# Summing the nine groups of products of a head with one strided reduce on DVE

## The chip, the cores and the metric

The kernel runs on one core of a Trainium2 chip. The metric is device time in microseconds, the median over runs. Engines: TensorE (PE) multiplies matrices, VectorE (DVE) and GpSimd (POOL) work element by element, ScalarE (ACT) applies functions and copies, SyncE (SP) issues DMAs.

## The reference, cut to what matters

Two blocks follow each other, for 16 batches of 128 channels by 256 positions, all in float32. The first is the one that the change touches:

```python
# k = v = ctx, q = layernorm(x); 16 heads of 8 channels
kv  = einsum('bhil,bhjl->bijhl', k, v)           # 8 x 8 products of channels, per head and position
y   = causal convolution of kv with ssm_kernel[h] along l
out = y + kv * D[h]
out = einsum('bijhl,bhil->bjhl', out, q)         # sum over i of out[i, j] * q[i]
x   = x + out
```

The second is a mixture of 8 experts: normalisation, a router that takes the best 2 of 8, `gelu(x W1 + b1) W2 + b2` for every expert, weighted by the router and added to x.

The product of channels i and j is symmetric, so the kernel convolves 40 of the 64 products: 5 distances d = 0..4 (ND) by 8 channels (DH). Each output channel j is then a sum of nine terms: five products "far" (distance d), and mirrored ones of distances 1 to 3, laid out in four more groups of eight with zeros in the gaps.

## The kernel before, in words

The 16 batches are worked in four groups (G = 4) of four (GB). Positions lie on the 128 partitions, in two chunks (NC), so a head has CB = 8 columns (2 chunks by 4 batches) of 40 products. Two heads are a step; a group has 8 steps.

For each step, POOL's `pairs` (L914) forms the products of keys `kv`, 640 elements per partition. TensorE's `convolve` (L300, L301) multiplies them by a Toeplitz matrix, head by head, into one of two PSUM banks `y_ps`; the bank is free when DVE has read it (`z_ok`). DVE's `times_q` (L640, L647) multiplies by the queries into a row of `z`, which has 72 words per column: nine groups of eight. Four adds then sum the groups: DVE adds the upper 32 words to the lower 32 for both heads at once (L657, 512 elements), then 16 to 16 (L657, 256), and POOL in `folds` adds 8 to 8 (L921) and last the ninth group (L927), into `o_sb`. DVE's adds of a step are issued one head at a time, each behind the `times_q` of the step that follows; `attend_rest` issues the last step's.

When all of a group is in `o_sb` (`o_ok`), TensorE transposes it (`attention_T`, L367), DVE adds it to x (`residual`, L677), and the second normalisation begins (L610 to L618 on DVE, L895 and L897 on POOL, L503 on ACT), then transposes (L376), the split into a high and a low part (`lows`, L787), logits and router (L703 to L749), the experts' first product (`up`, into `m1_ps`), the weighing (`weigh`, L762), the split of the weighed values (`hh` on ACT, `hl` on POOL L932 and on DVE L768), and the second product (`down`, `outputs`).

The order on every engine is written out by hand, in one `iteration(t, prev, tail, nxt)` per engine: group t's steps 6 and 7, the attention's end and the router, steps 0 to 5 of group t+1, and the experts of group t-1. The first group's steps run before the loop with little beside them. Between steps 1 and 4 of group 1, DVE and POOL also split the weights: `w2l`, `b2r` (L774) on DVE, `w1l` (L974) on POOL. The loop has two iterations; the last group's rest follows. In every DVE iteration the order around the change is: attend 6, weigh 2 and 3, attend 7, attend_rest, weigh 4 and 5, attend 0 of the next group, residual, weigh 6, norm2, weigh 7, attend 1, four `low`, `lows`, attend 2 and 3, router, attend 4, weigh 0, attend 5, weigh 1.

Of the kernel before, what the change touches and what calls it, by code (L numbers as in the profile page):

```python
# [19 lines left out]
H, DH = 16, 8  # L20
E, I = 8, 128
P = 128
# [3 lines left out]
CB = NC * GB  # L26
TOK = GB * P
ND = DH // 2 + 1
NPAIR = ND * DH
W = DH + ND - 1  # L30
HS = 2
STEPS = H // HS
HALF = H // 2
RING = 4
ZW = 72
CR = P // 2
# [4 lines left out]
def block_kernel(nc, x, k_src, toep_src, d_src, wgate, w1, b1t, w2, b2, out):  # L41
# [7 lines left out]
    with ctx:  # L49
        def sb(name, shape, dt=F32):  # L50
            return ctx.enter_context(nc.sbuf_tensor(name, shape, dt))
# [4 lines left out]
        def sem(name):  # L56
            return ctx.enter_context(nc.semaphore(name))
# [26 lines left out]
        kv = sb("kv", [P, RING, HS, CB * NPAIR])  # L84
        z = sb("z", [P, RING, HS, CB, ZW])
        o_sb = sb("o_sb", [P, CB, HD])
# [82 lines left out]
        z_ok = sem("z_ok")  # L169
        fold1 = sem("fold1")  # L170
        fold2 = sem("fold2")
        fold3 = sem("fold3")
        o_ok = sem("o_ok")
# [34 lines left out]
        def after(eng, s, value):  # L208

            if not isinstance(value, int) or value > 0:  # L210
                eng.wait_ge(s, value)
# [58 lines left out]
        def _(pe):  # L270
# [88 lines left out]
            def attention_T(g, nxt):  # L359

                pe.wait_ge(o_ok, (g + 1) * STEPS)
                for p in range(2):
                    if p == 0 and nxt:
                        pe.wait_ge(qx_ok[1], (g + 2) * NC)
                    for bb in range(2):
                        for c in range(NC):
                            t = nc.tensor.transpose(tr_ps[p][:, bb * L + c * P:bb * L + (c + 1) * P],  # L367
                                                    o_sb[:, c * GB + 2 * p + bb, :], ident[:])
                    t.then_inc(oT_ps, 1)
# [225 lines left out]
        def _(dve):  # L595
# [31 lines left out]
            def times_q(g, h):  # L627

                s, hh_ = h // HS, h % HS
                if h % HALF == 0:  # L630
                    dve.wait_ge(qx_ok[h // HALF], (g + 1) * NC)
                if hh_ == 0:
                    after(dve, o_ok, g * STEPS + s - RING + 1)
                dve.wait_ge(y_ok, g * H + h + 1)
# [3 lines left out]
                q_far = bass.AP(tensor=q.tensor, offset=q.offset, ap=[*q.ap[:2], [1, ND], [1, DH]])  # L638
                rows = z[:, s % RING, hh_, :, :]
                nc.vector.tensor_tensor(rows[:, :, 0:NPAIR].rearrange("p c (d i) -> p c d i", d=ND),  # L640
# [7 lines left out]

            def fold(g, s, k):

                if k == 0:
                    dve.wait_ge(z_ok, g * H + (s + 1) * HS)
                else:
                    dve.wait_ge(fold1, g * STEPS + s + 1)
                n = 32 >> k
                zz = z[:, s % RING].rearrange("p h c w -> p (h c) w")
                nc.vector.tensor_tensor(zz[:, :, 0:n], zz[:, :, 0:n], zz[:, :, n:2 * n],  # L657
                                        ALU.add).then_inc((fold1, fold2)[k], 1)

            def attend(g, s):  # L660

                for k in range(HS):
                    times_q(g, s * HS + k)
                    if s:
                        fold(g, s - 1, k)

            def attend_rest(g):

                for k in range(2):
                    fold(g, STEPS - 1, k)  # L670

# [190 lines left out]

            nc.vector.memset(z[:, :, :, :, NPAIR:ZW], 0.0)
            nc.vector.memset(comb2[:], 0.0)
# [26 lines left out]
        def _(pool):  # L891
# [23 lines left out]

            def folds(g, s):

                zz = z[:, s % RING].rearrange("p h c w -> p (h c) w")
                n = g * STEPS + s + 1
                pool.wait_ge(fold2, n)  # L920
                nc.gpsimd.tensor_tensor(zz[:, :, 0:8], zz[:, :, 0:8], zz[:, :, 8:16], ALU.add).then_inc(fold3, 1)  # L921
                pool.wait_ge(fold3, n)
                if s == 0:
                    after(pool, oT_ps, g * 2)
                dst = o_sb[:, :, s * HS * DH:(s + 1) * HS * DH].rearrange("p c (h j) -> p h c j", h=HS)
                zh = z[:, s % RING]
                nc.gpsimd.tensor_tensor(dst, zh[:, :, :, 0:8], zh[:, :, :, 64:72], ALU.add).then_inc(o_ok, 1)  # L927

            def low(n, e):
# [15 lines left out]
            def iteration(t, prev, tail, nxt):  # L945
# [6 lines left out]
                if prev:  # L952
                    low(n, 0)
                    low(n, 1)
                if tail:
                    folds(t, 5)
                    folds(t, 6)
                    folds(t, 7)
                    if nxt:
                        pairs(t + 1, 1)  # L960
                if prev:
# [6 lines left out]
                if nxt:  # L968
                    pairs(t + 1, 3)
                    folds(t + 1, 0)  # L970
                    pairs(t + 1, 4)
# [3 lines left out]
                if nxt:  # L975
                    folds(t + 1, 1)
                    pairs(t + 1, 5)
# [3 lines left out]
                if nxt:  # L981
                    folds(t + 1, 2)
                    pairs(t + 1, 6)
                    folds(t + 1, 3)
                    pairs(t + 1, 7)
                    folds(t + 1, 4)

# [64 lines left out]
```

## Time and profile before

| | |
|---|---|
| device time, median of 3 runs | 239.29 us (238.87 to 240.34) |
| span of the profiled execution, first to last instruction | 237.1 us |
| profiled execution's own time | not listed apart from the three runs; their median is 2.2 us above the span |
| busy: TensorE / DVE / POOL / ACT | 204.3 / 187.9 / 129.5 / 87.1 us |
| granted TensorE clock, mean | 0.978 |
| chain of waits, by engine | PE 43%, DVE 36%, issue 9%, POOL 6% |

The busy times overlap, so they do not add up to the span. The granted clock is given as a share of 2.4 GHz. DMA is busy mainly in the first 50 us, for the inputs and weights.

### The profile page before, as it was taken

Reading aid. Unit: us, or ns where it says so; the run is one execution under the profiler, and the core shown is the slowest. Engines: PE = TensorE matmul, PEld = TensorE weight load, DVE = VectorE, ACT = ScalarE, POOL = GpSimd, SP = SyncE. Lnnn points to the kernel's source line nnn. Section 1 sums busy time; section 2 is a strip of 40 time slices with the busy share of each in tenths; the row PEclk is TensorE's granted clock in tenths of the full one; section 3 lists DMA queues with packets and bytes.
Section 4 is the critical chain, followed back from the end, with each engine's and each line's share of the span. In section 5 each row is a group of like instructions: output and inputs, shape, how many; then the busy total and the mean of one; then the engine's idle time right before and its main releaser. Section 6 shows DMA issues by size and latency. Waiting matters only on the chain.

```text
span 237.1 us, 3509 instructions
## 1 busy us (share of the span) xinstructions
PE 204.3 (86%) x1048; PEld 154.6 (65%) x1048; DVE 187.9 (79%) x466; ACT 87.1 (37%) x160; POOL 129.5 (55%) x153
## 2 busy tenths in 40 slices
PE   0197666494989999989999999899999999999995
PEld 0074445262856568959766679688776797866784
DVE  5889998999888998998949989998479873723711
ACT  2270603130244374622243574141444363355500
POOL 6884887697545787625435994546345620307000
PEclk9999999959799999999999999999999999999999
DMA  6999120020002000000140000001000000100011
GB/s 226 373 347 292 38 66 0 3 68 0 0 0 66 6 0 0 3 0 24 66 133 0 0 0 0 0 1 65 25 0 0 0 4 22 44 22 3 0 44 44
DMA packets 9900, 11.77 MB, mean 50 GB/s; under 512 B 1120, under 2 KB 8352, under 8 KB 9888
## 3 DMA queue, kind: packets, MB, share of 16 engines
q1 hardware_dynamic: 9360, 11.10, 14.4%
q10 hardware_dynamic: 528, 0.52, 0.7%
q8 instruction: 6, 0.10, 0.2%
q14 instruction: 6, 0.05, 0.1%
HBM read 9.52 MB, written 2.10 MB: 49 GB/s over the span
## 4 chain that ended last, share of the span: by engine, by line
PE 43%; DVE 36%; issue 9%; POOL 6%; ACT 3%; DMA 2%; DVEq 1%; ACTq 0%; POOLq 0%
DVE z L657 10%; PE m_ps L274 6%; DVE z L640 5%; PE m_ps L275 5%; PE m_ps L276 5%; PE y_ps L300 4%; DVE z L647 4%; DVE st L610 4%; PE ob_ps L331 3%; POOL z L921 2%; DVE xl L787 2%; PE y_ps L301 2%; PE tr_ps L274 2%; PE ob_ps L274 2%; PE tr_ps L367 2%
## 5 line engine op out<-in xcount | busy, mean ns | idle before, releaser
L300 PE MATMUL y_ps<-kv,toep 128*128 128x320 f32 x128 | 51.1, 483 | 8.9 <-DVE z L647 7.8
L657 DVE TENSOR_TENSOR z<-z 128x512 f32<-128x512 f32 x64 | 50.1, 788 | 0.1
L921 POOL TENSOR_TENSOR z<-z 128x128 f32<-128x128 f32 x32 | 19.8, 620 | 42.8 <-DVE z L657 42.8
L914 POOL TENSOR_TENSOR kv<-kx 128x640 f32<-128x640 f32 x32 | 41.8, 1309 | 0.0
L762 DVE TENSOR_TENSOR hw<-hg,ob_ps 128x512 f32<-128x512 f32 x32 | 21.2, 680 | 17.2 <-PE ob_ps L331 15.0
L526 ACT ACTIVATE hg<-m_ps,b_sb 128x512 f32<-128x512 f32 x32 | 21.9, 696 | 32.9 <-PE m_ps L276 32.9
L640 DVE TENSOR_TENSOR z<-y_ps,qx 128x320 f32<-128x320 f32 x64 | 30.8, 481 | 4.0 <-PE y_ps L301 3.2
L301 PEld LDWEIGHTS y_ps<-kv,toep 128*128 128x128 f32 x128 | 26.0, 203 | 11.6 <-issue 2.4
L300 PEld LDWEIGHTS y_ps<-kv,toep 128*128 128x128 f32 x128 | 21.8, 202 | 16.7 <-issue 7.6
L532 ACT CAST hh<-hw 128x512 fp32r<-128x512 f32 x32 | 19.6, 627 | 28.5 <-DVE hw L762 28.4
L301 PE MATMUL y_ps<-kv,toep 128*128 128x160 f32 x128 | 29.2, 311 | 0.0
L274 PE MATMUL m_ps<-xh,w1h 128*128 128x512 f32 x64 | 27.6, 432 | 0.0
L932 POOL TENSOR_TENSOR hl<-hw,hh 128x512 fp32r<-128x512 f32 x16 | 21.0, 1330 | 7.8 <-ACT hh L532 7.8
L276 PE MATMUL m_ps<-xh,w1l 128*128 128x512 f32 x64 | 25.3, 395 | 0.0
L275 PE MATMUL m_ps<-xl,w1h 128*128 128x512 f32 x64 | 25.2, 394 | 0.0
L503 ACT ACTIVATE xn<-x_sb,sh,rs 128x256 f32<-128x256 f32 (+1 forms) x32 | 16.6, 590 | 16.3 <-POOL sh L897 16.0
L647 DVE TENSOR_TENSOR z<-y_ps,qx 128x192 f32<-128x192 f32 x64 | 22.0, 343 | 0.0
L927 POOL TENSOR_TENSOR o_sb<-z 128x128 f32<-128x128 f32 x32 | 19.0, 592 | 2.7 <-POOL z L921 0.3
L895 POOL TENSOR_TENSOR rs<-mo,half 128x4 f32<-128x4 f32 x8 | 8.8, 1103 | 13.5 <-DVE mo L618 13.5
L274 PE MATMUL m_ps<-w2h,hh 128*128 128x256 f32 x48 | 14.6, 304 | 1.5 <-DVE hl L768 1.5
L274 PEld LDWEIGHTS m_ps<-xh,w1h 128*128 128x128 f32 x64 | 12.0, 188 | 5.8 <-issue 3.5
L285 PE MATMUL tr_ps<-ident,xn 128*128 128x128 f32 x32 | 5.2, 314 | 11.1 <-ACT xn L503 11.1
(124 smaller groups left out, 409.1 us busy)
## 6 DMA issues: line engine op xcount, KB each, us to landing
kx<-k SPq DMA_DIRECT2D x8, 384.0 KB, 3.1
toep<-ssm SPq DMA_DIRECT2D x4, 512.0 KB, 8.5
out<-x_sb SPq DMA_DIRECT2D x16, 128.0 KB, 1.7
x_sb<-x SPq DMA_DIRECT2D x1, 1024.0 KB, 12.7
hw<-w SPq DMA_DIRECT2D x2, 512.0 KB, 11.5
hg<-w SPq DMA_DIRECT2D x1, 1024.0 KB, 5.2
x_sb<-x ACTq DMA_DIRECT2D x1, 512.0 KB, 4.0
x_sb<-x SPq DMA_DIRECT2D x1, 512.0 KB, 7.3
```

The lines of the kernel that those rows point to most:

```text
L274: nc.tensor.matmul(o, ah, bh, start=start, stop=False)
L275: nc.tensor.matmul(o, ah, bl, start=False, stop=False)
L276: return nc.tensor.matmul(o, al, bh, start=False, stop=stop)
L300: nc.tensor.matmul(yp[:, 0:2 * n], toep[:, h, 0:P], k, start=True, stop=False)
L301: nc.tensor.matmul(yp[:, n:2 * n], toep[:, h, P:2 * P], k[:, 0:n], start=False, stop=True).then_inc(y_ok, 1)
L526: nc.scalar.activation(hg[:, e % RING, :], m1_ps[e % 2][:], ACT.Gelu, bias=b1_sb[:, e:e + 1], scale=1.0).then_inc(gelu_ok, 1)
L640: nc.vector.tensor_tensor(rows[:, :, 0:NPAIR].rearrange("p c (d i) -> p c d i", d=ND), yv, q_far, ALU.mult)
L647: nc.vector.tensor_tensor(mirror, yv[:, :, 1:ND - 1, :], q_near, ALU.mult).then_inc(z_ok, 1)
L657: nc.vector.tensor_tensor(zz[:, :, 0:n], zz[:, :, 0:n], zz[:, :, n:2 * n], ALU.add).then_inc((fold1, fold2)[k], 1)
L762: nc.vector.tensor_tensor(hw[:, e % RING, :], hg[:, e % RING, :], ob_ps[e % 2][:], ALU.mult).then_inc(hw_ok, 1)
L914: nc.gpsimd.tensor_tensor(dst, near, far, ALU.mult).then_inc(kv_ok, 1)
L921: nc.gpsimd.tensor_tensor(zz[:, :, 0:8], zz[:, :, 0:8], zz[:, :, 8:16], ALU.add).then_inc(fold3, 1)
```

## The change

The four adds of a step become two reduces on DVE, one for each head. `fold(g, h)` views a head's 72 words per column as 9 groups by 8 and sums along the groups' axis, straight into `o_sb`; it stands behind `times_q` of the head that follows. POOL's `folds` are gone, and with them the semaphores fold1 to fold3. `o_ok` counts heads in place of steps, and the wait for the transposes of the group before (`oT_ps`), which stood on POOL, now stands on DVE ahead of a group's first fold. That fold is in `attend(t + 1, 0)`, ahead of `residual(t)`. The buffer `z` holds 4 heads in place of 4 steps.

```diff
-ZW = 72
+ZR = 4
+NG = 9
+ZW = NG * DH
...
-        z = sb("z", [P, RING, HS, CB, ZW])
+        z = sb("z", [P, ZR, CB, ZW])
...
-                pe.wait_ge(o_ok, (g + 1) * STEPS)
+                pe.wait_ge(o_ok, (g + 1) * H)
...
-                if hh_ == 0:
-                    after(dve, o_ok, g * STEPS + s - RING + 1)
+                after(dve, o_ok, g * H + h - ZR + 1)
...
-            def fold(g, s, k):
-
-                if k == 0:
-                    dve.wait_ge(z_ok, g * H + (s + 1) * HS)
-                else:
-                    dve.wait_ge(fold1, g * STEPS + s + 1)
-                n = 32 >> k
-                zz = z[:, s % RING].rearrange("p h c w -> p (h c) w")
-                nc.vector.tensor_tensor(zz[:, :, 0:n], zz[:, :, 0:n], zz[:, :, n:2 * n],
-                                        ALU.add).then_inc((fold1, fold2)[k], 1)
+            def fold(g, h):
+
+                dve.wait_ge(z_ok, g * H + h + 1)
+                if h == 0:
+                    after(dve, oT_ps, g * 2)
+                terms = z[:, h % ZR].rearrange("p c (n j) -> p c j n", n=NG)
+                nc.vector.reduce_sum(o_sb[:, :, h * DH:(h + 1) * DH], terms, AX).then_inc(o_ok, 1)
 
             def attend(g, s):
 
-                for k in range(HS):
-                    times_q(g, s * HS + k)
-                    if s:
-                        fold(g, s - 1, k)
+                for h in range(s * HS, (s + 1) * HS):
+                    times_q(g, h)
+                    if h:
+                        fold(g, h - 1)
 
             def attend_rest(g):
 
-                for k in range(2):
-                    fold(g, STEPS - 1, k)
+                fold(g, H - 1)
...
-            nc.vector.memset(z[:, :, :, :, NPAIR:ZW], 0.0)
+            nc.vector.memset(z[:, :, :, NPAIR:ZW], 0.0)
...
-            def folds(g, s):
...
```

On POOL the eight calls of `folds` in an iteration are taken out; the order of the rest stays.

## Rows read from the trace of the kernel before

**Rows 1.** The page's busy table: busy us (share of span) xinstructions.
```profile
PE 204.3 (86%) x1048; PEld 154.6 (65%) x1048; DVE 187.9 (79%) x466; ACT 87.1 (37%) x160; POOL 129.5 (55%) x153
```

**Rows 2.** Groups by form, DVE: xcount | busy us, mean ns | idle before.
```profile
L657 DVE TENSOR_TENSOR z<-z 128x512 f32<-128x512 f32 x32 | 28.6, 894 | 0.0
L657 DVE TENSOR_TENSOR z<-z 128x256 f32<-128x256 f32 x32 | 21.8, 682 | 0.1
...
L722 DVE TENSOR_REDUCE lsum<-lexp 128x4 f32<-128x32 f32 x4 | 0.7, 176 | 0.0
```

**Rows 3.** Groups by form, POOL: the two adds of the folds.
```profile
L921 POOL TENSOR_TENSOR z<-z 128x128 f32<-128x128 f32 x32 | 19.8, 620 | 42.8 <-DVE z L657 42.8
L927 POOL TENSOR_TENSOR o_sb<-z 128x128 f32<-128x128 f32 x32 | 19.0, 592 | 2.7 <-POOL z L921 0.3
```

**Rows 4.** Timeline, DVE, first group: start us, duration us, then the instruction.
```profile
16.84 1.47 DVE L781 TENSOR_TENSOR toep<-toep,hg 128x512 f32<-128x512 f32 x1
...
26.64 0.48 DVE L640 TENSOR_TENSOR z<-y_ps,qx 128x320 f32<-128x320 f32 x1
...
27.31 0.68 DVE L657 TENSOR_TENSOR z<-z 128x512 f32<-128x512 f32 x1
27.91 0.48 DVE L640 TENSOR_TENSOR z<-y_ps,qx 128x320 f32<-128x320 f32 x1
...
28.57 1.23 DVE L657 TENSOR_TENSOR z<-z 128x256 f32<-128x256 f32 x1
...
41.41 1.28 DVE L677 TENSOR_TENSOR x_sb<-x_sb,tr_ps 128x512 f32<-128x512 f32 x2 [0.68 <-PE tr_ps L367]
...
45.06 0.49 DVE L640 TENSOR_TENSOR z<-y_ps,qx 128x320 f32<-128x320 f32 x1
```

**Rows 5.** Timeline, POOL: a product of keys, and the large subtraction.
```profile
28.27 1.25 POOL L914 TENSOR_TENSOR kv<-kx 128x640 f32<-128x640 f32 x1
...
52.32 4.71 POOL L974 TENSOR_TENSOR w1l<-hw,w1h 128x2048 fp32r<-128x2048 f32 x1
```

**Rows 6.** Timeline, DVE, group 1 from 51 to 62 us.
```profile
51.53 1.10 DVE L774 TENSOR_TENSOR b2r<-b_sb,b2r 32x256 fp32r<-32x256 f32 x1
...
53.33 4.24 DVE L657 TENSOR_TENSOR z<-z 128x512 f32<-128x512 f32 x1
...
61.57 0.18 DVE L703 TENSOR_REDUCE lmax<-tr_ps 128x4 f32<-128x32 f32 x1
```

**Rows 7.** Windows: stretch, length; busy PE, PEld, DVE, ACT, POOL; granted clock; DMA.
```profile
88.63:138.63 50.00, 48.21 (x262) 37.62 (x262) 43.92 (x116) 20.55 (x40) 28.96 (x35) 1.00 0.09 27
45.00:50.00 5.00, 2.79 (x10) 1.99 (x11) 5.00 (x9) 2.88 (x6) 4.33 (x4) 0.64 0.20 58
```

**Rows 8.** Waits, 80 to 180 us: total us, times, longest.
```profile
PE m_ps L274 <- DVE hl L768: 1.5, 2, 0.7
...
PE ob_ps L331 <- DVE hw L762: 0.8, 2, 0.4
```

**Rows 9.** Timeline, DVE, the first loop iteration.
```profile
95.46 1.74 DVE L657 TENSOR_TENSOR z<-z 128x512 f32<-128x512 f32 x1
...
98.12 4.06 DVE L768 TENSOR_TENSOR hl<-hw,hh 128x512 fp32r<-128x512 f32 x4
...
121.76 0.69 DVE L762 TENSOR_TENSOR hw<-hg,ob_ps 128x512 f32<-128x512 f32 x1 [2.84 <-PE ob_ps L331]
...
130.19 0.96 DVE L657 TENSOR_TENSOR z<-z 128x256 f32<-128x256 f32 x1
131.08 1.27 DVE L762 TENSOR_TENSOR hw<-hg,ob_ps 128x512 f32<-128x512 f32 x2
...
136.36 1.27 DVE L762 TENSOR_TENSOR hw<-hg,ob_ps 128x512 f32<-128x512 f32 x2
```

**Rows 10.** Timeline, DVE and POOL, the last group's steps 6 and 7.
```profile
176.67 0.49 DVE L640 TENSOR_TENSOR z<-y_ps,qx 128x320 f32<-128x320 f32 x1 [0.77 <-PE y_ps L301]
...
185.07 0.45 POOL L927 TENSOR_TENSOR o_sb<-z 128x128 f32<-128x128 f32 x1
```

More of the change, by code:

```diff
@@ L169, in block_kernel @@
         z_ok = sem("z_ok")
-        fold1 = sem("fold1")
-        fold2 = sem("fold2")
-        fold3 = sem("fold3")
         o_ok = sem("o_ok")
@@ L627, in times_q @@
             def times_q(g, h):
-                s, hh_ = h // HS, h % HS
                 if h % HALF == 0:
                     dve.wait_ge(qx_ok[h // HALF], (g + 1) * NC)
-                if hh_ == 0:
-                    after(dve, o_ok, g * STEPS + s - RING + 1)
+                after(dve, o_ok, g * H + h - ZR + 1)
                 dve.wait_ge(y_ok, g * H + h + 1)
@@ L638, in times_q @@
                 q_far = bass.AP(tensor=q.tensor, offset=q.offset, ap=[*q.ap[:2], [1, ND], [1, DH]])
-                rows = z[:, s % RING, hh_, :, :]
+                rows = z[:, h % ZR, :, :]
                 nc.vector.tensor_tensor(rows[:, :, 0:NPAIR].rearrange("p c (d i) -> p c d i", d=ND),
@@ L914, in pairs @@
                 nc.gpsimd.tensor_tensor(dst, near, far, ALU.mult).then_inc(kv_ok, 1)
-            def folds(g, s):
[L918 to L927, printed above, removed]
             def low(n, e):
@@ L954, in iteration @@
                     low(n, 1)
[L955 to L960, printed above, removed]
+                if tail and nxt:
+                    pairs(t + 1, 1)
                 if prev:
@@ L969, in iteration @@
                     pairs(t + 1, 3)
-                    folds(t + 1, 0)
                     pairs(t + 1, 4)
@@ L975, in iteration @@
                 if nxt:
-                    folds(t + 1, 1)
                     pairs(t + 1, 5)
@@ L981, in iteration @@
                 if nxt:
-                    folds(t + 1, 2)
                     pairs(t + 1, 6)
-                    folds(t + 1, 3)
                     pairs(t + 1, 7)
-                    folds(t + 1, 4)
             nc.gpsimd.memset(half[:], -0.5)
```

## The prediction

> **What bounds the kernel now.** I read the busy table first: TensorE is busy for 86% of the span and DVE for 79% [rows 1], so neither is free everywhere and the stages have to be looked at one by one. The groups by form then price what is exchanged. The 32 first adds and 32 second adds of DVE (L657) take 28.6 and 21.8 us, at means of 894 and 682 ns; POOL's two adds take 19.8 and 19.0 us [rows 2, 3].
>
> The timelines show three regimes. In the **first group** DVE alone sets the pace. The two multiplies of a head start 0.67 us before the add behind them (26.64 to 27.31), the add of 512 takes 0.60 us from start to start (27.31 to 27.91), and the add of 256 that follows lasts 1.23 us [rows 4], because POOL's 1.25 us product of keys (L914), begun at 28.27, ends at 29.52 [rows 5]. Both read two operands from SBUF, and the later one waits until the other is done. Around **52 to 62 us** the same wait is at its dearest: one add of 512 lasts 4.24 us, until POOL's 4.71 us subtraction is over [rows 5, 6]. The **loop** is TensorE's: 48.21 of 50.00 us from one attention transpose to the next, DVE 43.92, POOL 28.96 [rows 7]. What is left to DVE there is short: in two iterations TensorE waits twice for `hl` (1.5 us together) and twice for `hw` (0.8 us) [rows 8], and DVE itself has one idle stretch, 2.84 us before 121.76 [rows 9].
>
> **What is removed and added.** Per head pair (a step), DVE loses an add of 512 and one of 256, POOL loses two adds of 128. DVE gains two reduces, one per head, of 8 x 8 sums over 9 terms: 576 elements read, 64 written. POOL's 39 us go, but POOL is busy 55% [rows 1] and its queue is early nearly everywhere, so this in itself pays only at the end of a group. The halved clearing of `z` lies ahead of the first input's arrival; it costs nothing, and nothing if that cover went, since it gets shorter.
>
> **The price of one reduce** is the disputed term. Call it r, from start to start. The low end: DVE's reduce of 32 elements lasts 176 ns [rows 2] and its add of 512 0.68 us [rows 4], so 1.05 ns an element; 576 elements then last 0.75 us, and 0.08 of it overlaps what follows (27.31 + 0.68 against 27.91), so r = 0.67. The high end: no DVE row reads single words at a hop. Every large one reads words side by side, eight or more, while this reduce steps 8 words (32 bytes) between any two terms. The slowest rate per element in the trace is POOL's 4.71 us for 2048, 2.30 ns [rows 5], which gives 1.39. In front of neither end stands a reason that excludes it: the small reduce has its terms side by side, the slow row is another engine's. The low row is nearer in engine, but its access is the very thing that changes, so I take the middle, **r = 1.03** (1.67 ns an element).
>
> The Trainium skill, "Vector Engine (DVE) Microarchitecture Reference", section on the rate slope and the access granule, speaks against the change: a DVE port streams at full rate only through runs of two or more adjacent 4-byte words; for a source hopping every element it measured 1.73 ns an element, for some small steps 2.50. No row here can show it. By 1.73 the sum below would end at 254, by 2.50 at 276.
>
> **The sum, stage by stage**, for r = 0.67 / 1.03 / 1.39. A step's adds cost 0.60 + 0.33 = 0.93 us when nothing holds them (256 elements by the rate above last 0.41, less the 0.08).
>
> (a) First group, to the residual at 41.41. The third head starts at 18.31, where the diagonal's add of 16.84 ends [rows 4]. 14 heads of 0.67 + r follow, the last reduce (r + 0.07, its wait for its own product now being bare), two multiplies of the next group's first two heads (1.33), and one reduce more: the change puts `fold(g, 0)` of the next group ahead of the residual, behind a wait for both attention transposes. Those end within the two multiplies. 29.0 + 16r: 39.8 / 45.5 / 51.3. At the two dearer prices the first reduce also pushes the diagonal's add behind a POOL product, about 1.2. Against 41.41: **-1.7 / +5.3 / +11.1**.
>
> (b) 45.06 to 61.57. The 4.24 us stall does not vanish with the add that suffers it. The `b2r` subtraction in front, now 1.10 us at 51.53 [rows 6], has two SBUF inputs too; POOL, with no folds in its queue, begins its 4.71 us subtraction behind `w2l` rather than at 52.32 and ends it at about 55.6 (56.0 at the high price) instead of 57.03. `b2r` is held until then, 0.3 us follow, then four heads of 0.67 + r. The router's maximum comes at 61.2 / 62.7 / 64.5: **-0.3 / +1.1 / +2.9**.
>
> (c) The half iteration up to the weighing at 131.08, which TensorE awaits. Steps 5 and 6 start at TensorE's pace; they have four reduces in place of 1.86 us of adds and 0.55 us of waiting for POOL (the add at 130.19 lasts 0.96 [rows 9]). 4r - 2.41 is 0.3 / 1.7 / 3.15, and it comes twice: **+0.6 / +3.4 / +6.3**.
>
> (d) The other half, from there to `hl` and `xl`. Between the end of the two weighings (132.28) and the next ones (136.36) lie 4.08 us, 1.34 of multiplies and 2.74 of adds; three reduces and the bare wait take 3r + 0.07. The reduce ahead of the residual adds r. Step 1 has 2r for 0.93 and a wait of 1.07 (1.74 at 95.46). The four `low` subtractions at 98.12 take 4.06 where four adds of that form unheld take 2.4 [rows 4, 9]; without POOL's folds I give them half of the difference back, 0.8. Together 6r - 5.5: 0.7 at the middle, 2.9 at the top, and at the low end the gain stops at the 0.7 us that TensorE waits for `hl`. Twice: **-1.4 / +1.4 / +5.7**.
>
> (e) Last group. From 176.67 two steps, two weighings and the last reduce make 180.6 + 5r, against POOL's last add ending at 185.52 [rows 10]; step 5 before it adds 2r - 0.93 less the 0.77 idle. **-1.0 / +0.6 / +3.1**, the low one cut from -1.6 because TensorE is nearly full behind it.
>
> The router's chain, and attend(4) behind it, cost nothing in the loop at the middle price: 2 x 1.03 - 0.93 = 1.1 us against 2.84 idle. If that idle were gone it would be 1.1 an iteration. Last, the clock: 45 to 50 us, behind a TensorE pause, was granted 0.64 [rows 7]. Longer pauses in the first 60 us can bring more such stretches; I put 1.5 us for it in the two slower cases.
>
> Sums: -3.8 / +13.3 / +30.6 us on the profiled execution's span of 237.1. The median of the three runs, 239.29, is 2.2 us above that span; I take the 2.2 as what lies around it and keep it: 235.5 / **252.6** / 269.9.
>
> **The rivals.** *Single words at no extra price* (r = 0.67). For it: every DVE row fits one rate, whatever its outer pattern, and the small reduces cost what adds cost. Against it: all those rows have neighbours. It ends on the other side, at 235.5, because the reduce has only one SBUF input and is not held by POOL, whose holds make the adds' means 894 and 682 instead of 680 and about 410. It decides below r = 0.76, 1.20 ns an element, in the first group, where DVE sets the pace. The Trainium skill's "SBUF — State Buffer", section on who interferes with whom, says that a reduce never contends with GpSimd; the small reduces agree, 176 ns in all four [rows 2], though none of them need have met POOL.
>
> *Twice an element's time or more* (r from 1.28 up to the bound). For it: the word next to the wanted one may be fetched and thrown away each time, 2 x 1.05 ns. DVE then runs out of its idle time in the loop as well, in (c) and (d). Between the middle and the top the sum rises by 48 us per us of r: 265 to 270.
>
> *Full rate, but held by POOL like the adds.* The hold at 28.57 is worth 0.8 us (1.23 for about 0.41). One per step, with 43 of the 64 reduces on the path (without the clock's term the sum rises by 15.6 us between the low and the middle price, over 0.36 us of r), makes 32 x 0.8 x 43/64 = 17 on 235.5: 253. Durations tell it from my forecast: 0.75 for most and near 1.5 for some. Against it: every lengthened DVE row here has two SBUF inputs.
>
> **Numbers.** Forecast (1.45 to 1.95 ns an element) 0.40, twice or more 0.27, full rate 0.28, held 0.05. A change of under 1% is what a measurement here can hardly tell from none. Full rate falls to faster by over 1% with 0.19 and within 1% with 0.08 (235.5 is 1.6% below the median, with terms of (b) and (d) able to take the gain away); everything else is slower, with the rest of full rate: 0.73. The range is 234 to 270: it leaves out the lower part of full rate, 0.07, and what lies above the bound, 0.11.
>
> **What would show it.** The reduce group's mean: 0.75 us at full rate, 1.11 in the forecast, 1.35 and up for the second rival. A head's cycle in the first group: 1.70 us, against 1.34 at full rate. The residual at 41.41 comes at 46.7; `b2r` is stretched to the end of POOL's big subtraction; the loop's period grows from 50.0 to 52.4, with TensorE waiting for `hw` over 1.5 us an iteration. I am wrong if the reduce's mean is off 1.11, or if its price is right and the loop's period does not move.

## The result, and the profile after

The changed kernel takes 257.43 us, median of four runs (255.1 to 258.89), against 239.81 for four runs of the kernel before beside them: a ratio of 1.074, with an interval of 1.068 to 1.080. The profiled execution took 258.19 us with a span of 256.5, which is 19.4 more than the span before. The ratios here and below compare fast runs alone; one run of `e4_warm` (260.62 us) and one of `e6b_split_before` (241.0) fell in a slow state with a lower clock and count in those medians, but not in the ratios.

From the page after: the busy table, the row of the granted clock (40 slices of 6.4 us, in tenths), and the chain that ended last by engine.
```profile
PE 213.3 (83%) x1048; PEld 158.0 (62%) x1048; DVE 214.3 (84%) x466; ACT 87.3 (34%) x160; POOL 91.2 (36%) x89
...
PEclk9997999957988977999999999999999999999999
...
DVE 42%; PE 36%; issue 13%; POOL 3%; ACT 3%; DMA 2%; DVEq 1%; ACTq 0%; POOLq 0%
```
Against [rows 1] POOL lost 38.3 us, as its 64 adds went, and DVE gained 26.4. DVE is now the busiest engine and the largest part of the chain.

The groups by form for the new reduce and `b2r` (xcount | busy us, mean ns | idle before), and then the reduce's line by itself (ns, minimum/median/maximum).
```profile
L652 DVE TENSOR_REDUCE o_sb<-z 128x64 f32<-128x576 f32 x64 | 77.1, 1210 | 0.5 <-PE tr_ps L366 0.4
...
L767 DVE TENSOR_TENSOR b2r<-b_sb,b2r 32x256 fp32r<-32x256 f32 x1 | 3.4, 3446 | 0.0
```
```profile
L652 DVE TENSOR_REDUCE o_sb<-z x64: 1157/1199/1323, 16.0 to 203.3; 128x64 f32<-128x576 f32 x64
```
64 reduces take 77.1 us where DVE's two adds took 28.6 + 21.8 [rows 2]: 26.7 us more, DVE's whole growth. The small spread matters too. The shortest and the longest differ by 0.17 us, in a kernel where an add of 0.68 us could last 4.24 [rows 6]: the reduce isn't held by POOL.

The timeline of DVE after: one head of the first group, the residual, the waits on POOL around 54 to 76 us, and the `low` subtractions.
```profile
28.76 0.47 DVE L637 TENSOR_TENSOR z<-y_ps,qx 128x320 f32<-128x320 f32 x1
...
29.42 1.18 DVE L652 TENSOR_REDUCE o_sb<-z 128x64 f32<-128x576 f32 x1
30.53 0.47 DVE L637 TENSOR_TENSOR z<-y_ps,qx 128x320 f32<-128x320 f32 x1
...
57.41 3.45 DVE L767 TENSOR_TENSOR b2r<-b_sb,b2r 32x256 fp32r<-32x256 f32 x1
...
67.94 0.18 DVE L696 TENSOR_REDUCE lmax<-tr_ps 128x4 f32<-128x32 f32 x1
...
72.31 1.14 DVE L733 TENSOR_SCALAR tden<-texp 128x4 f32<-128x4 f32 x1 [1.10 <-POOL texp L923]
...
113.14 3.00 DVE L761 TENSOR_TENSOR hl<-hw,hh 128x512 fp32r<-128x512 f32 x4
```
A head's cycle is 30.53 - 28.76 = 1.77 us, and a reduce takes 30.53 - 29.42 = 1.11 from start to start: that is r. It replaces the pattern of [rows 4].

The windows after (as in [rows 7]), and the window of before that answers to the first of them. The first two lines of after end at the second and the third residual; the last two are parts of the first line.
```profile
75.56:104.21 28.65, 25.81 (x92) 17.75 (x93) 24.24 (x50) 11.51 (x25) 9.87 (x9) 0.82 0.05 15
104.21:157.38 53.17, 50.08 (x263) 37.80 (x262) 51.10 (x115) 20.57 (x39) 19.13 (x18) 1.00 0.07 25
76.00:84.00 8.00, 8.00 (x29) 5.71 (x30) 6.94 (x13) 2.37 (x4) 0.00 (x0) 0.81 0.16 48
90.00:102.00 12.00, 10.84 (x35) 7.47 (x36) 9.25 (x16) 5.22 (x15) 7.72 (x7) 0.72 0.01 3
```
```profile
68.67:89.45 20.78, 19.68 (x88) 13.80 (x88) 19.06 (x49) 10.21 (x23) 13.54 (x18) 1.00 0.06 21
```
The full iteration, 104.21 to 157.38, grew from 50.00 to 53.17 us with the clock at its full 2.4 GHz in both. DVE's work in it rose from 43.9 to 51.1 us, which is 96% of it, and what DVE idles fell from 6.1 to 2.1: the loop, which was TensorE's, is now DVE's. In the first half iteration a second thing is at work: the clock fell to 0.82 of it, from 1.00 before.

By stages, each ending at the start of the instruction named (starts from the two timelines):

| stage, to | before | after | more | forecast |
|---|---|---|---|---|
| first residual | 41.41 | 46.43 | +5.0 | +5.3 |
| router's maximum | 20.16 | 21.51 | +1.35 | +1.1 |
| last sum of `comb` | 7.10 | 7.62 | +0.5 | 0 |
| second residual | 20.78 | 28.65 | +7.9 | +3.15 |
| third residual | 50.00 | 53.17 | +3.2 | +2.4 |
| fourth residual | 46.82 | 48.25 | +1.4 | -0.1 |
| end of span | 50.8 | 50.9 | +0.0 | 0 |
| clock | | | (above) | +1.5 |
| sum | 237.1 | 256.5 | **+19.4** | **+13.3** |

The forecast's column puts its terms where the stages end. A half iteration of (c) and (d) up to a residual is 1.7 + (4r - 2.67) = 3.15 at r = 1.03; step 1 and the `low` subtractions, 2r - 2.8 = -0.74, stand behind the residual.

### The profile page after: what moved, and what is told of

It is laid out like the page before. It is cut to its first block, busy times and chain, and to the rows that moved or that the text cites. A ratio compares the mean times of both kernels' runs of the same rounds, so it can differ in the third digit from the quotient of the medians.

```text
span 256.5 us, 3429 instructions
## 1 busy us (share of the span) xinstructions
PE 213.3 (83%) x1048; PEld 158.0 (62%) x1048; DVE 214.3 (84%) x466; ACT 87.3 (34%) x160; POOL 91.2 (36%) x89
## 4 chain that ended last, share of the span: by engine, by line
DVE 42%; PE 36%; issue 13%; POOL 3%; ACT 3%; DMA 2%; DVEq 1%; ACTq 0%; POOLq 0%
DVE o_sb L652 12%; PE m_ps L273 6%; DVE z L637 5%; DVE z L644 5%; PE m_ps L274 5%; PE m_ps L275 5%; DVE st L609 4%; PE ob_ps L330 3%; DVE hw L755 3%; PE y_ps L299 2%; DVE hl L761 2%; DVE xl L780 2%; DVE x_sb L670 2%; PE ob_ps L273 2%; DMA x_sb<-x 2%
## 5 line engine op out<-in xcount | busy, mean ns | idle before, releaser
L652 DVE TENSOR_REDUCE o_sb<-z 128x64 f32<-128x576 f32 x64 | 77.1, 1210 | 0.5 <-PE tr_ps L366 0.4
L907 POOL TENSOR_TENSOR kv<-kx 128x640 f32<-128x640 f32 x32 | 40.2, 1272 | 10.5 <-PE y_ps L300 10.5
L273 PE MATMUL m_ps<-xh,w1h 128*128 128x512 f32 x64 | 29.0, 454 | 0.0
L912 POOL TENSOR_TENSOR hl<-hw,hh 128x512 fp32r<-128x512 f32 x16 | 20.3, 1284 | 20.3 <-ACT hh L531 20.3
L274 PE MATMUL m_ps<-xl,w1h 128*128 128x512 f32 x64 | 26.7, 417 | 0.0
L275 PE MATMUL m_ps<-xh,w1l 128*128 128x512 f32 x64 | 26.5, 414 | 0.0
L918 POOL TENSOR_TENSOR exp<-euler,second 128x4 f32<-128x4 f32 x4 | 4.0, 1010 | 43.8 <-DVE lrec L719 43.8
L273 PEld LDWEIGHTS m_ps<-xh,w1h 128*128 128x128 f32 x64 | 12.7, 198 | 6.2 <-issue 3.7
L330 PE MATMUL ob_ps<-cT,pickr 16*128 16x512 f32 x32 | 14.0, 477 | 1.8 <-DVE hw L755 1.8
L275 PEld LDWEIGHTS m_ps<-xh,w1l 128*128 128x128 f32 x64 | 12.9, 201 | 3.2
```

Of the source, the lines that this page charges most:

```text
L273: nc.tensor.matmul(o, ah, bh, start=start, stop=False)
L274: nc.tensor.matmul(o, ah, bl, start=False, stop=False)
L275: return nc.tensor.matmul(o, al, bh, start=False, stop=stop)
L330: nc.tensor.matmul(ob_ps[e % 2][:], pickr[:, e, :], cT[0:2 * E, :], start=True, stop=True).then_inc(cb_ok, 1)
L652: nc.vector.reduce_sum(o_sb[:, :, h * DH:(h + 1) * DH], terms, AX).then_inc(o_ok, 1)
L907: nc.gpsimd.tensor_tensor(dst, near, far, ALU.mult).then_inc(kv_ok, 1)
```

## The experiments

**Which step between words costs the time?** `e1_hops` keeps the changed kernel and lets each head's reduce read with a hop of its own. Nearly all heads then sum other words than the right ones, always 576 into 64 sums. `z` is twice as wide for it. Shown, abridged, is the form for heads whose neighbouring sums start one word apart (hops 8 to 16); the other hops are laid out so that 576 words are read once each.
```diff
-                terms = z[:, h % ZR].rearrange("p c (n j) -> p c j n", n=NG)
-                nc.vector.reduce_sum(o_sb[:, :, h * DH:(h + 1) * DH], terms, AX).then_inc(o_ok, 1)
+                terms = bass.AP(tensor=zr.tensor, offset=zr.offset,
+                                ap=[zr.ap[0], [2 * ZW, CB], [1, DH], [hop, NG]])   # hop = HOPS[h]
+                nc.vector.reduce_sum(dst, terms, AX).then_inc(o_ok, 1)
```


> One change: each head's reduce reads its nine words at another hop. Heads 0 to 15 read with hops of 8, 1, 9, 10, 11, 12, 13, 14, 15, 16, 16, 32, 64, 2, 4, 8 words, always 576 words into 64 sums (so other words than the right ones are summed, except for hop 8). Theory S (the price is that of single words at a hop): hop 1 lasts 0.75 us, 176 ns for 32 elements and 1.05 ns for each further one; every hop of 2 and more lasts longer, hop 8 the 1.20 us of the changed kernel's profile, and small hops may differ from large ones. Theory R (a reduce into 64 sums of nine costs 1.2 us whatever it reads, for instance some 7 ns for each sum): all sixteen last 1.16 to 1.32 us. Theory E (only some hops are dear, for instance even ones or multiples of 8): 9, 11, 13 and 15 come at 0.75 us. The time as a whole decides nothing.

The timeline of DVE, first group: the hops 8, 1 and 9, then the 64 and the 2 (start us, duration us).
```profile
16.29 1.20 DVE L676 TENSOR_REDUCE o_sb<-z 128x64 f32<-128x576 f32 x1
18.81 0.74 DVE L676 TENSOR_REDUCE o_sb<-z 128x64 f32<-128x576 f32 x1
20.14 1.17 DVE L676 TENSOR_REDUCE o_sb<-z 128x64 f32<-128x576 f32 x1
...
37.38 1.14 DVE L676 TENSOR_REDUCE o_sb<-z 128x64 f32<-128x576 f32 x1
39.10 0.75 DVE L676 TENSOR_REDUCE o_sb<-z 128x64 f32<-128x576 f32 x1
```
Side by side the 576 elements take 0.74 us, the rate of DVE's adds. From 9 to 64 words the hop costs 1.12 to 1.17 us, nearly whatever its size, and at 8 it costs 1.20. So the price belongs to the hop and not to the sum. Each of these durations is that of one reduce in the first group. At hop 2 the reduce lasts 0.75, as good as free, which S had not expected; R and E fall.

**Where does the price begin?** `e9_small_hops` is the same kernel with the list 8, 1, 2, 3, 4, 5, 6, 7, 8 and repeats.
```diff
+HOPS = [-8, -1, -2, -3, -4, -5, -6, -7, -8, 1, 2, 4, -2, -3, -4, -8]   # negative: the form of the diff above
```


> As the list of hops before, with small ones: heads 0 to 15 read their nine words at hops of 8, 1, 2, 3, 4, 5, 6, 7, 8, then 1, 2, 4 in the form that covers 576 words once, then 2, 3, 4, 8; in the first nine and the last four neighbouring sums start one word apart and share words (other words than the right ones are summed). The list before had 0.75 us for hops of 1 and 2 and 1.11 to 1.20 for 4 and more. Theory G (the port is fed in pieces of 16 bytes or of like size, and an access pays when it lands in another piece than the last): hop 3 lies between, near 1.0, hops 4 to 8 alike at 1.1 to 1.2. Rival T (a threshold between 2 and 4 words, all or nothing): hop 3 is 0.75 or 1.2, nothing between. The time as a whole decides nothing.

The timeline of DVE, hops 2, 3 and 4.
```profile
21.36 0.74 DVE L676 TENSOR_REDUCE o_sb<-z 128x64 f32<-128x576 f32 x1
22.68 0.96 DVE L676 TENSOR_REDUCE o_sb<-z 128x64 f32<-128x576 f32 x1
24.22 1.19 DVE L676 TENSOR_REDUCE o_sb<-z 128x64 f32<-128x576 f32 x1
```
The hops 1 to 8 last 0.74, 0.74, 0.96, 1.19, 1.22, 1.22, 1.21 and 1.21 us. Of the reads at hop 2 every second one lies in a new piece of 16 bytes, at hop 3 three of four, from hop 4 on all of them: free, half the price, the whole price. T falls, and the three prices are those of theory G. The repeats of 2 and 3 lasted 0.75 and 0.97, and hops of 1 and 2 in the other form 0.78. That it is pieces of 16 bytes is worked out from these prices alone: a run in which the same hop starts elsewhere in such a piece, which would test them directly, was not made.

**What is the hop worth in the whole kernel?** `e2_adjacent` lets every reduce read the nine words that lie side by side.
```diff
-                terms = z[:, h % ZR].rearrange("p c (n j) -> p c j n", n=NG)
+                terms = z[:, h % ZR].rearrange("p c (j n) -> p c j n", n=NG)
```


> The changed kernel with one edit: the reduce sums nine words that lie side by side (other words than the right ones), so it has the same count, queue and waits, and only the hop is gone. Theory S: the reduce lasts 0.75 us against 1.21, and the kernel takes what the prediction gave for the low price, 235.5 us, ratio to before 0.98 (0.97 to 0.995). The residual of the first group, at 46.4 in the changed kernel, is at about 39.8. Theory R (the reduce itself is slow): reduce 1.2 us, 257 us, ratio 1.07. Theory O (the order costs something, the first reduce ahead of the residual and the wait for the transposes): reduce 0.75 us but ratio over 1.00.

It took 237.58 us, a ratio of 0.990 (0.984 to 0.995) to the kernel before. The group by form, and one window:
```profile
L652 DVE TENSOR_REDUCE o_sb<-z 128x64 f32<-128x576 f32 x64 | 47.0, 740 | 0.9 <-PE tr_ps L366 0.9
```
```profile
66.60:80.00 13.40, 12.84 (x46) 8.73 (x46) 11.12 (x33) 4.26 (x7) 1.89 (x3) 0.87 0.11 31
```
257.4 - 237.6 = 20 us hang on the hop alone, with what it does to the clock: the reduces are shorter by 30.1 us together, and the gain is two thirds of that. The rest of the change, four adds and POOL's share exchanged for two reduces, is a small gain. The low sum of the prediction, 235.5, was missed by 2 us. Its first residual came at 39.24, its second at 90.02 against 89.45 before: the window shows a clock of 0.87 where the stretch of before has 1.00.

**Is it the reduce, or that DVE does all of the sum?** `e3_four_adds` is the kernel before with POOL's two adds moved to DVE.
```diff
+                if k == 3:
...
+                    nc.vector.tensor_tensor(dst, zh[:, :, :, 0:8], zh[:, :, :, 64:72], ALU.add).then_inc(o_ok, 1)
+                    return
...
                     if s:
-                        fold(g, s - 1, k)
+                        fold(g, s - 1, 2 * k)
+                        fold(g, s - 1, 2 * k + 1)
...
-                    folds(t, 5)
```


> The kernel before with POOL's two adds of a step moved to DVE behind its own two; POOL's folds are gone as in the changed kernel, no reduce. A step then costs DVE 0.60 + 0.33 + 2 x 0.20 = 1.33 us unheld, the same as two reduces at the low price, but each add can be held by POOL's products. Theory S: moving the work off POOL is not what hurts; without holds the sum is the low price's, 235.5, and one hold of 0.4 to 0.8 us a step on some of the 32 steps brings 238 to 246, ratio 0.99 to 1.03. Rival M (it is the move of all summing to DVE that costs, with whatever instructions): near the changed kernel, ratio 1.05 to 1.08.

It took 269.79 us, a ratio of 1.126 (1.119 to 1.133): slower than the change under study, and far above every expectation. Its groups by form on DVE:
```profile
L664 DVE TENSOR_TENSOR z<-z 128x512 f32<-128x512 f32 x32 | 27.1, 845 | 0.0
L664 DVE TENSOR_TENSOR z<-z 128x256 f32<-128x256 f32 x32 | 24.2, 758 | 1.1
L660 DVE TENSOR_TENSOR o_sb<-z 128x128 f32<-128x128 f32 x32 | 14.0, 438 | 1.1
L664 DVE TENSOR_TENSOR z<-z 128x128 f32<-128x128 f32 x32 | 13.3, 417 | 0.1
```
The four adds take 78.6 us, a little more than the 64 dear reduces (77.1). The adds of 128 last 0.27 to 0.29 us where nothing holds them, and 0.42 and 0.44 on average; single ones reach 1.24. Each of four adds with two SBUF inputs can be held behind a POOL product, and the reduce has only one such input. The expectation had named that hold and made it too small: one of 0.4 to 0.8 us on some of the 32 steps. Unheld, the four adds would take 32 x (0.68 + 0.41 + 0.28 + 0.29) = 53 us, so the holds came to 25 us, 0.8 us for every step. Its second residual came at 104.78, much as in the change, but the full iteration behind it took 58.1 us, against 53.2 in the change and 50.0 before. TensorE's clock was 0.91 of the full one over that iteration, so a part of the 8 us is the clock's; how much, no run here separates.

**What did the low clock cost?** `e4_warm` fills TensorE's pauses with products that nobody reads.
```diff
+            def warm(count):
+                for _ in range(count):
+                    nc.tensor.matmul(ob_ps[0][:, 0:P], ident[:], ident[:], start=True, stop=True)
...
+                    if isinstance(g, int) and (g == 0 or g == 1 and 1 <= s <= 4):
+                        warm(4)
                     after(pe, z_ok, g * H + h - 1)
...
+                if isinstance(n, int) and n == 0:
+                    warm(16)
                 pe.wait_ge(route, (n + 1) * ROUTE)
```


> The changed kernel with idle TensorE kept busy: four matmuls of 128x128 into an unused bank ahead of each head's wait for its y bank in the first group and in steps 1 to 4 of the second, and sixteen ahead of the first wait for the router's weights. In the changed kernel's profile the stretch from 75.6 to 104.2 us took 28.7 us at a granted clock of 0.82, against 20.8 us at 1.00 before, where the prediction had 1.7 us more. Theory C (five to six of those 7.9 us are the lower clock, brought on by TensorE's longer pauses): the granted clock stays at 1.00 for most of the span, the stretch falls to 22 to 25 us, the whole to 250 to 254, ratio 1.04 to 1.06. Rival L (DVE's lateness alone makes the stretch long, the clock only goes along with it): stretch within 1 us of 28.7, ratio 1.07 to 1.08, also where the clock is 1.00.

It took 257.37 us, a ratio of 1.071 (1.066 to 1.077). The window from its last sum of `comb` to its second residual:
```profile
78.25:103.20 24.95, 22.38 (x104) 15.73 (x104) 24.26 (x49) 11.51 (x25) 9.90 (x9) 1.00 0.06 17
```
The stretch took 24.95 us instead of 28.65, with the same 24.2 us of DVE work: the clock's part is 3.7 us, and the reduces' 24.95 - 20.78 = 4.2. The changed kernel's own trace agrees: in its next iteration, at a clock of 1.00, the same stretch takes 157.38 - 132.44 = 24.94 us. That is for the profiled execution. The four runs of the changed kernel took 255.1, 256.67, 258.19 and 258.89 us at mean clocks of 0.972, 0.960, 0.953 and 0.934, so the clock's part differs from run to run.

The total did not gain, because the filling itself stood in the way earlier: the first two heads waited 1.81 and 1.04 us for TensorE's products, the third started at 20.73 instead of 18.13, and the first residual came at 49.09 instead of 46.43.

**Is it the early wait for the attention's transposes?** `e5_first_late` moves the group's first reduce behind the third head's multiplies.
```diff
-                    if h:
+                    if h == 2:
+                        fold(g, 0)
+                    if h > 1:
                         fold(g, h - 1)
```


> The changed kernel with a group's first reduce moved from ahead of the residual to behind the first multiply of step 1, so that residual and normalisation no longer stand behind it. Theory D (a reduce ahead of the residual costs its length, as the prediction's (a) and (d) add it): residual of the first group at 45.3 in place of 46.4, and the first router maximum, at 67.9, earlier by as much; in all 1 to 3 us, ratio to before 1.062 to 1.070. Rival W (DVE's work is only reordered; what follows up to the router's maximum is DVE's own queue): residual 1.1 earlier, router maximum within 0.3 of 67.9, ratio unchanged at 1.07.

It took 257.6 us, a ratio of 1.074 (1.070 to 1.079), no different from the change. The first residual came at 46.32, where D and W both had it 1.1 us earlier. It could not tell: the edit also moves the first group's own first reduce. In the changed kernel that one ran at 16.00, ahead of the diagonal's add, and the third head started at 18.13; here it ran behind the third head's multiplies, which started at 18.07, and lengthened the chain by as much as was taken off its end. Nor does D or W describe what happened behind the residual (timeline of DVE):
```profile
54.62 3.73 DVE L769 TENSOR_TENSOR wgl<-wg_sb,wgh 128x16 fp32r<-128x16 f32 x1
58.28 3.40 DVE L769 TENSOR_TENSOR w2l<-hg,w2h 128x2048 fp32r<-128x2048 f32 x1
```
DVE's subtractions of the weights' low parts were now issued after POOL's `w1l` had begun. An instruction of 16 elements lasted 3.73 us, and the router's maximum came at 70.97, 3.0 later. The half iteration behind it was shorter by as much, 25.87 us from `comb` to the second residual instead of 28.65, and a full iteration took 52.59 us instead of 53.17. In all, moving the reduce bought nothing, and its own worth was not isolated.

**Does one long POOL instruction matter?** `e6a_split_after` cuts `w1l`, on POOL, into four, in the changed kernel, and `e6b_split_before` does so in the kernel before.
```diff
-                    nc.gpsimd.tensor_tensor(w1l[:], w1_raw, w1h[:].bitcast(F32), ALU.subtract).then_inc(w1l_ok, 1)
+                    for c in range(NC):
+                        for i in range(0, E, 4):
+                            part = slice(i, i + 4)
+                            nc.gpsimd.tensor_tensor(w1l[:, c, part], w1_raw[:, c, part], w1h[:, c, part].bitcast(F32),
+                                                    ALU.subtract).then_inc(w1l_ok, 1)
```


> The changed kernel with POOL's one subtraction of 2048 elements (w1l, 4.7 us unheld) cut into four of 512. Theory H (b2r, 3.45 us for 0.35 us of work, is held to the end of the POOL instruction in progress, and DVE gets its turn between two of them): b2r lasts at most 1.6 us, the first router maximum comes about 2 us earlier (66), the whole 1.5 to 2.5 us less, ratio 1.060 to 1.067. Rival Q (POOL keeps its turn over instructions that stand back to back, or something else stretches b2r): b2r stays at 3 us or more and the time at 257.

> The kernel before with the same cut of POOL's large subtraction into four. Theory H: the add of 512 that lasted 4.24 us takes at most 1.6, a few others up to 1.2 each as they meet the later parts, and the first router maximum moves from 61.6 to 59 to 60; the time falls by 1 to 2.5 us, ratio 0.990 to 0.996. Rival N (the parts hold four DVE adds in turn, and nothing is gained): ratio 1.00, router maximum at 61 to 62.

The timelines of DVE, first of the changed kernel with the cut, then of the kernel before with it:
```profile
57.33 1.42 DVE L767 TENSOR_TENSOR b2r<-b_sb,b2r 32x256 fp32r<-32x256 f32 x1
```
```profile
53.28 0.99 DVE L657 TENSOR_TENSOR z<-z 128x512 f32<-128x512 f32 x1
```
`b2r` lasts 1.42 us instead of 3.45, and the add of 512 lasts 0.99 instead of 4.24 [rows 6]. Theory H holds: the waiting engine gets its turn between two of POOL's instructions, though these stand back to back. The changed kernel went to 255.94 us, a ratio of 1.069 (1.064 to 1.074), its router's maximum 2.1 us earlier. The kernel before went to 238.4, a ratio of 0.994 (0.990 to 0.997): its maximum came 2.9 us earlier, and its second residual at 90.09, 0.6 later than without the cut. Timeline of TensorE and window:
```profile
66.98 0.66 PE L319 MATMUL tr_ps<-ident,comb 128*128 128x128 f32 x4 [3.65 <-DVE comb L749]
```
```profile
66.70:80.00 13.30, 13.02 (x42) 8.84 (x43) 9.51 (x30) 3.58 (x6) 4.05 (x6) 0.74 0.11 30
```
TensorE had paused for 3.65 us instead of 0.94, and the 13.3 us behind that ran at 0.74 of the clock. Up to the second residual of this execution the low clock had taken the gain back.

**Does the pause bring the low clock?** `e7_warm_once` is the changed kernel with 12 idle products ahead of the first wait for the router alone; `e8_split_warm` is the kernel before with these and the cut.
```diff
+                if isinstance(n, int) and n == 0:
+                    warm(12)
                 pe.wait_ge(route, (n + 1) * ROUTE)
```


> The changed kernel with twelve matmuls of 128x128 into an unused bank ahead of TensorE's one wait of 3.41 us for the router's weights (at 75.8), and nothing added elsewhere. With 4 such matmuls ahead of every early head as well, the first group's residual came 2.7 us later, and the stretch from the weights to the second residual fell from 28.7 to 25.0 us at a granted clock of 1.00. Theory C1 (the pause of 3.41 us brings on the lower clock of the stretch behind it): stretch about 25 us at a clock of 0.97 or more, first residual unmoved at 46.4, whole 253 to 254, ratio 1.055 to 1.06. Rival C2 (the lower clock there comes from the many short pauses of the first group and of steps 1 to 4, or from the stretch itself): clock there stays at 0.8 to 0.9, ratio 1.065 to 1.075.

> The kernel before with POOL's large subtraction in four parts, and twelve matmuls of 128x128 into an unused bank ahead of TensorE's first wait for the router's weights. With the split alone the router's maximum came 2.9 us earlier, but TensorE's pause there grew from 0.94 to 3.65 us, the stretch from the weights to the second residual from 20.8 to 23.4, and the granted clock from 66.7 to 80 was 0.74. Theory C1 (that pause brings on the lower clock of the 13 us behind it, and it eats the split's gain): clock there 0.97 or more, stretch 21 us, whole 235.5 to 236.5, ratio 0.980 to 0.986. Rival C2 (the stretch is long because something else is late, or the filling costs what it brings): ratio 0.99 to 1.00 as with the split alone.

`e8_split_warm` took **236.82 us**, a ratio of 0.987 (0.982 to 0.992): the fastest kernel of this study, ahead of the kernels before and after. Its interval and that of the cut alone (0.990 to 0.997) overlap a little, and the filling without the cut was not tried in the kernel before. TensorE's timeline and the window:
```profile
66.92 0.66 PE L326 MATMUL tr_ps<-ident,comb 128*128 128x128 f32 x4 [0.96 <-DVE comb L756]
```
```profile
66.70:80.00 13.30, 12.50 (x51) 8.46 (x51) 12.07 (x35) 4.56 (x8) 6.72 (x9) 1.00 0.11 31
```
The transposes start at the same time, the pause ahead of them is 0.96 us instead of 3.65, the clock is whole, and the second residual comes at 87.39 instead of 90.09. Theory C1 holds there: with the rest unchanged, filling the pause brings the clock back. In the changed kernel it did not carry over. `e7_warm_once` took 259.2 us, a ratio of 1.083 (1.077 to 1.089), with these windows:
```profile
76.00:84.00 8.00, 7.39 (x34) 5.16 (x33) 7.86 (x19) 2.37 (x4) 0.00 (x0) 1.00 0.16 52
90.00:102.00 12.00, 11.51 (x31) 8.02 (x32) 8.59 (x14) 4.29 (x11) 7.87 (x7) 0.57 0.00 1
```
The stretch that the products had warmed rose from 0.81 to 1.00, but the later one fell from 0.72 to 0.57, so that comb to second residual took 28.31 us against 28.65, at a mean clock of 0.82 as before the edit. C1's first stretch came as it said and its 25 us did not; C2's clock of 0.8 to 0.9 is what came, though C2 did not foresee that the low clock would only come later, nor a ratio above 1.075. Its profiled execution also had its first residual 1.3 us later, at 47.70, ahead of anything that was edited. DVE's timeline shows where: its first products came from TensorE 0.8 us later (the first reduce starts at 16.81 instead of 16.00), and the diagonal's add behind it lasted 1.56 us instead of 1.09. Why TensorE was later there no run shows.

What brings the low clock at 90 to 102 us stays open. TensorE's timeline after shows three short pauses at the start of that stretch, and the same three in the next iteration:
```profile
88.53 0.81 PE L299 MATMUL y_ps<-kv,toep 128*128 128x320 f32 x2 [1.01 <-DVE z L644]
...
92.00 0.49 PE L330 MATMUL ob_ps<-cT,pickr 16*128 16x512 f32 x1 [0.63 <-DVE hw L755]
...
144.78 0.81 PE L299 MATMUL y_ps<-kv,toep 128*128 128x320 f32 x2 [1.02 <-DVE z L644]
...
148.25 0.49 PE L330 MATMUL ob_ps<-cT,pickr 16*128 16x512 f32 x1 [0.64 <-DVE hw L755]
```
They are the same to 0.01 us, yet the clock of the second place is 1.00 throughout. The pauses at that place alone are therefore not the cause. The lines are the first and the last of the three. A long pause ahead of the router's weights is not enough by itself either: in `e3_four_adds` it was 3.01 us, and the 8 us behind it ran at 1.00, with 0.57 at 92 to 104 us. In `e1_hops` it was 0.96 us, the clock behind it 1.00, and at 88 to 100 us 0.72. After pauses of 3.00 to 3.65 us in the other runs the first 8 us ran at 0.50 to 0.80.

## Why the prediction was right, and where it was off

The forecast was 252.6 us and the median 257.43, inside the range, on the side forecast, and by the mechanism forecast: a price per hopping word between the two bounds. How near it came is in part luck: r = 1.03 was the middle of two bounds from unlike rows, and no row pointed to it. And the range, 234 to 270, is wide enough to hold the full-rate outcome as well. By the median the forecast fell 4.8 us short; the stages below are those of the profiled execution, where it is 19.4 - 13.3 = 6.1. Point by point:

- **The price.** Forecast r = 1.03, measured 1.11 (mean duration 1.21 us, forecast 1.11, and a head's cycle of 1.77 for 1.70). The step that was mis-sized is "I take the middle": the true price lies between the middle and the second rival's 1.28. The sum counts 16 + 4 + 8 + 12 + 7 = 47 of the 64 reduces in (a) to (e), so 0.08 us is 3.8 of the 6.1 us by which it fell short. (The prediction's 43 is the slope below the middle, where two gains are cut off; above the middle its own slope is 48.) In numbers of an element it is (1.11 - 0.067) / 576 = 1.81 ns by starts (the 0.067 is what r holds beside the elements, 0.67 less 576 x 1.05 ns), and (1.20 - 0.176) / 544 = 1.88 ns by durations, from the 32-element reduce of [rows 2] to this one. The Trainium skill's "Vector Engine (DVE) Microarchitecture Reference", rate slope and access granule, measured 1.73 for a hopping source and 2.50 for some small steps; the runs here lie near the first and show the second at none of the hops that were tried between 1 and 64. Its rule that only runs of two adjacent words go at full rate is not what the runs show: single words at hop 2 last 0.74 us, as adjacent ones do. Here the measurement decides.
- **The rival at full rate** was wrong about the price, and right about its worth: `e2_adjacent` gives the time below before that it named, within 2 us. **Held like the adds** was wrong: all 64 reduces lie within 1157 to 1323 ns. On this the Trainium skill's "SBUF — State Buffer", who interferes with whom, and the trace agree. **Twice or more** was wrong too, though the price leans that way.
- **(a)** +5.0 for a forecast +5.3, by errors that cancel, so the closeness is luck. 29.0 + 16r at r = 1.11 is 46.8, measured 46.43; the third head started at 18.13, not at 18.31, and the wait of 0.07 did not come. But the 1.2 us for the diagonal's add did not come: it ended at 18.2, as before (17.12 + 1.09), and not at 19.5. The price's 16 x 0.08 = 1.3 stood in its place. It can come: in `e7_warm_once` that add started 0.8 us later and was held to 1.56.
- **(b)** was right in its mechanism. The stall went from the add to `b2r`, which ends at 60.86 with POOL's `w1l` (53.91 + 6.66 = 60.57). +1.35 for +1.1. `e6a_split_after` shows it by removal. The prediction let POOL's subtraction run behind DVE's `w2l`, and in effect it did, though it was issued with it and lasted 6.66 us instead of 4.71 [rows 5]. The timelines of the changed kernel, and then of `e5_first_late`:
```profile
53.90 2.28 DVE L767 TENSOR_TENSOR w2l<-hg,w2h 128x2048 fp32r<-128x2048 f32 x1
...
53.91 6.66 POOL L949 TENSOR_TENSOR w1l<-hw,w1h 128x2048 fp32r<-128x2048 f32 x1
```
```profile
53.82 4.51 POOL L951 TENSOR_TENSOR w1l<-hw,w1h 128x2048 fp32r<-128x2048 f32 x1
```
  In the six traces in which `w1l` and `w2l` start within 0.01 us of each other, `w1l` lasts 6.66 to 6.68 us; in `e3_four_adds` and `e5_first_late` it starts ahead of `w2l` and lasts 4.54 and 4.51. So POOL is held by DVE in turn.
- **(c) and (d)** held in their total and not in their places. The full iteration took +3.2, and the two formulas at r = 1.11 give 3.2. But by stages the two kernels' timelines give +1.1 from residual to router's maximum (19.46 to 20.60), +0.4 in the router's chain (7.20 to 7.63) and +1.6 from there to the residual (23.34 to 24.94), where the formulas put -0.6, 0 and +3.8. The four reduces of steps 2 and 3 were in no term of the sum; they lie on DVE's chain, which is now the bound. In the last part DVE's work grew by 5.3 us (19.4 to 24.7), and its idle time swallowed 3.7 of them, more than I gave it. That the sum comes out is luck. (The `low` subtractions cost 3.00 us, near my 3.26.) For the last stage the formulas give +0.6, and 1.4 was measured, again with +1.2 up to the router's maximum and +0.5 in the chain.
- **What TensorE waits for** was named wrongly. Forecast was `hw` with over 1.5 us an iteration. The waits after, 75 to 200 us (us in total, times, longest):
```profile
PE tr_ps L318 <- DVE comb L742: 3.4, 1, 3.4
PE y_ps L299 <- DVE z L644: 3.4, 4, 1.0
PE ob_ps L330 <- DVE hw L755: 1.8, 3, 0.6
```
  The wait for `hl` of [rows 8] is gone, `hw` has risen from 0.8 to 1.8 over two and a half iterations, and, beside the one pause of 3.4 us for the router's weights at 75.84, most of the new waiting is for `z`: the next head's product waits until the multiplies behind a reduce have read `y_ps`.
- **The router's chain** was costed at nothing and cost 0.5 us. `tden` lasts 1.14 us where its form took 0.34 on average before: POOL, free of folds, now runs a product of keys beside it.
- **The clock** was the second mis-sized term, 1.5 us where 3.7 was measured (`e4_warm`), and misplaced: I had looked at the first 60 us, and it fell at 76 to 102.

The sum closes: 3.8 (price) + 2.2 (clock beyond its 1.5) + 0.5 (chain) + 0.8 (last stage beyond the formula) - 1.2 (diagonal) = 6.1 us, the amount missed. Two remainders of 0.4 us cancel in it: (a) came out earlier than its formula, and the second residual later.

The expectation that was most wrong was that for `e3_four_adds`. It took the unheld durations and a hold on some steps, where the trace has 0.8 us of holds for each; the price of a second SBUF input beside a busy POOL has to be put on every small DVE add.

Not tried: a layout of `z` in which the nine terms lie at most two words apart. The multiplies that write `z` would then hop, and what a hop costs on the side that is written was not measured.

## What to carry to other kernels

Before a strided reduce replaces a tree of adds, look at the hop: at two 4-byte words it was free, at three it cost half of the price (as if each read in a new piece of 16 bytes counted, beyond one in two), and from a hop of four words on each read costs about 1.9 ns instead of 1.04, worked out alike from the duration over the small reduce's, (0.740 - 0.176) / 544. Compare with what the adds cost as held beside POOL and not as they cost alone, since the kernel with four held adds was slower (269.8 us, a part of it the clock's) than that with two dear reduces (257.4). And when an edit shortens a chain that TensorE waits for, look at the granted clock behind the wait: cutting `w1l` gave a ratio of 0.994, and 0.987 when TensorE was kept busy through the pause. And when an engine becomes the bound of a loop, redo the sum from its whole busy time (51.1 of 53.2 us here), not from the terms that the old bound left open.

## What the hardware showed that I had not expected

- A DVE reduce of single words at hop 2 runs like adjacent words (0.74 us for 576), hop 3 lies between (0.96), 4 to 8 cost 1.19 to 1.22, and 9 to 64 a little less (1.12 to 1.17).
- DVE and POOL change over between instructions even where POOL's queue is never empty: `b2r` behind one `w1l` 3.45 us, behind a quarter of it 1.42. The other side of it: an instruction of 16 elements can last 3.73 us. The hold works both ways: POOL's `w1l`, issued with DVE's `w2l` of 2.28 us, lasted 6.66 us for 4.51.
- The same pauses of TensorE (1.01 and 0.63 us) stood beside a clock of 0.72 in one iteration and 1.00 in the next, and a pause of 3.01 us stood ahead of 8 us at 1.00 in `e3_four_adds`. A pause alone, short or long, doesn't tell the clock.
